# Attention's layer norm in five reloads of 4, 4, 8, 8 and 8 tiles, made by ScalarE and GpSimd, with TensorE multiplying the identity ahead of it

## The edit

The reload is cut at tiles 4, 8, 16 and 24, and the norm's statistics, root, inverse and shift are taken once per reload. ScalarE and GpSimd share the normalising by a list of makers; VectorE normalises no tile. VectorE takes the statistics of a part before it inverts the part ahead of it, and copies the first batch's Gram matrix ahead of the last part's aggregates. TensorE, once GpSimd has issued the experts' last addition, multiplies the identity by itself 20 times into a bank whose content the first link overwrites.

```diff
+RELOADS = ((0, 4), (4, 8), (8, 16), (16, 24), (24, 32))
...
-        quarter = TILES // 4
-        for n, landed in enumerate(reloaded):
-            sp.dma_start(X[:, n * quarter:(n + 1) * quarter, :],
-                         dst[n * quarter * P:(n + 1) * quarter * P, :].rearrange("(i p) d -> p i d", p=P)
+        for (first, end), landed in zip(RELOADS, reloaded):
+            sp.dma_start(X[:, first:end, :],
+                         dst[first * P:end * P, :].rearrange("(i p) d -> p i d", p=P)
                          ).then_inc(landed, 16)
...
+    MAKERS = "apap" * 2 + "apappapp" * 3
+    WARM = 20
...
     def gpsimd(pool):
+        pool.sem_inc(late, 1)
+        for n, (first, end) in enumerate(RELOADS):
+            pool.wait_ge(ln_ready, n + 1)
+            for i in range(first, end):
+                if MAKERS[i] == "p":
+                    pool.tensor_scalar(f[:, i, :], X[:, i, :], rstd[:, i:i + 1], shift[:, i:i + 1],
+                                       ALU.mult, ALU.add).then_inc(normed["p"], 1)
...
+        def measure(n):
+            first, end = RELOADS[n]
+            dve.wait_ge(x_loaded[n], 16)
+            for i in range(first, end):
+                dve.bn_stats(stats[:, i, :], X[:, i, :]).then_inc(measured, 1)
+
+        def aggregate(n):
+            first, end = RELOADS[n]
+            dve.wait_ge(measured, end)
+            for i in range(first, end):
+                dve.bn_aggr(moments[:, i, :], stats[:, i, :]).then_inc(aggregated, 1)
+
+        def invert(n):
+            part = slice(*RELOADS[n])
+            dve.wait_ge(std_done, n + 1)
+            dve.reciprocal(rstd[:, part], rstd[:, part]).then_inc(inverse, 1)
+            dve.wait_ge(inverse, n + 1)
             dve.scalar_tensor_tensor(out=shift[:, part], in0=moments[:, part, 0], scalar=-1.0,
                                      in1=rstd[:, part], op0=ALU.mult,
                                      op1=ALU.mult).then_inc(ln_ready, 1)
 
-        dve.wait_ge(ln_ready, 4)
-        for i in range(TB, TILES):
-            dve.tensor_scalar(f[:, i, :], X[:, i, :], rstd[:, i:i + 1], shift[:, i:i + 1],
-                              ALU.mult, ALU.add).then_inc(f_second, 1)
...
-        take_gram(0)
+        last_part = len(RELOADS) - 1
+        measure(0)
+        aggregate(0)
+        for n in range(1, last_part + 1):
+            measure(n)
+            invert(n - 1)
+            if n == last_part:
+                take_gram(0)
+            aggregate(n)
+        invert(last_part)
         link_copy(0, 0)
         link_copy(0, 1)
...
         root(0)
-        act.wait_ge(ln_ready, 2)
-        normalise(0, TB // 2)
+        normalise(0)
         root(1)
+        normalise(1)
+        root(2)
         take_turned(0)
-        normalise(TB // 2, 3 * TB // 4)
+        normalise(2)
         take_turned(1)
-        normalise(3 * TB // 4, TB)
-        for g in range(2, NB):
+        root(3)
+        normalise(3)
+        take_turned(2)
+        take_turned(3)
+        root(4)
+        normalise(4)
+        for g in range(4, NB):
             take_turned(g)
...
+        pe.wait_ge(late, 1)
+        for _ in range(WARM):
+            pe.matmul(psum[:, CHAIN, 0:P], ident[:], ident[:], start=True, stop=True)
...
-                pe.wait_ge(f_first if tile < TB else f_second, tile % TB + 1)
+                by = MAKERS[tile]
+                pe.wait_ge(normed[by], MAKERS[:tile + 1].count(by))
```

More of the change, by code:

```diff
@@ L1762, in attention @@
     mix = sb("mix", [P, BATCH, DM])
+    MAKERS = "apap" * 2 + "apappapp" * 3
+    WARM = 20
+    assert RELOADS[-1][1] == TILES == len(MAKERS)
     loaded = sem("loaded")
-    chain = sem("chain")
+    late = sem("late")
+    measured = sem("measured")
+    aggregated = sem("aggregated")
     std_done = sem("std_done")
+    inverse = sem("inverse")
     ln_ready = sem("ln_ready")
-    f_first = sem("f_first")
-    f_second = sem("f_second")
+    normed = {by: sem(f"normed_{by}") for by in "ap"}
     turned = sem("turned")
@@ L1875, in scalar, with root, normalise @@
     def scalar(act):
-        def root(h):
-            part = slice(h * TB, (h + 1) * TB)
-            act.wait_ge(chain, 2 * TB * (h + 1))
+        def root(n):
+            part = slice(*RELOADS[n])
+            act.wait_ge(aggregated, RELOADS[n][1])
             act.activation(rstd[:, part], moments[:, part, 1], ACT.Sqrt, bias=eps[:]).then_inc(std_done, 1)
[L1881 to L1884, removed]
+        def normalise(n):
+            act.wait_ge(ln_ready, n + 1)
+            for i in range(*RELOADS[n]):
+                if MAKERS[i] == "a":
+                    act.activation(f[:, i, :], X[:, i, :], ACT.Identity, bias=shift[:, i:i + 1],
+                                   scale=rstd[:, i:i + 1]).then_inc(normed["a"], 1)
         def take_turned(g):
@@ L2029, in build @@
             room = room_of(nc, rest, early, E, FF, DM, TILES)
-            reloaded = [nc.alloc_semaphore(f"reloaded{n}") for n in range(4)]
+            reloaded = [nc.alloc_semaphore(f"reloaded{n}") for n in range(len(RELOADS))]
             home_2 = {"f_at": lambda i: room["f"][:, i, :], "f_T": room["f_T"], "psum": room["psum"]}
```

## The program it belongs to

```python
x = x + _L0_attn_a_ref(_layernorm(x, axis=-1), ...)      # a state-space mixer
x = x + _L0_ffn_ref(_layernorm(x, axis=-1), ...)         # eight experts, tokens chosen by each expert
x = x + _L0_attn_b_ref(_layernorm(x, axis=-1), L0_attn_b_wq, L0_attn_b_wk, L0_attn_b_wv, L0_attn_b_wo)
x = x + _L0_ffn_ref(_layernorm(x, axis=-1), ...)         # the experts again

def _L0_attn_b_ref(x, wq, wk, wv, wo):
    Q = jnp.einsum('bne,de->bnd', x, wq)
    K = jnp.einsum('bne,de->bnd', x, wk)
    V = jnp.einsum('bne,de->bnd', x, wv)
    energy = jnp.einsum('bnd,bne->bde', K, V)
    context = jnp.einsum('bnd,bde->bne', Q, energy)
    context = context * jnp.asarray(math.sqrt(3.0 / D), dtype=context.dtype)
    return jnp.einsum('bnd,ed->bne', context, wo)
```

## Baseline

| what | value |
|---|---|
| time, median of 3 runs | 815.0 us (813.37 to 817.38) |
| span of the profiled execution | 811.7 us |
| TensorE matmul busy | 613.8 us (76%) |
| GpSimd busy | 605.4 us (75%) |
| VectorE busy | 560.7 us (69%) |
| ScalarE busy | 506.0 us (62%) |
| mean granted TensorE clock | 0.875 |

### One profiled run, no edit

The page is one execution under the profiler, slowest core; times in us unless marked ns, Lnnn a source line. Parts: engine busy times, 40 slices in busy tenths (PEclk is TensorE's granted clock), DMA queues, the critical chain, the costliest instruction groups (busy, mean ns, idle before and its releaser), DMA issues. The chain is left out here.

```text
span 811.7 us, 11414 instructions
## 1 busy us (share of the span) xinstructions
PE 613.8 (76%) x3747; PEld 460.3 (57%) x3747; DVE 560.7 (69%) x1014; ACT 506.0 (62%) x1020; POOL 605.4 (75%) x428
## 2 busy tenths in 40 slices
PE   7859999799997999967868726999443861589842
PEld 5427667487674876756657515766333750457531
DVE  5488989899898998999989588232116569822210
ACT  2478999787987889978896485433113369122400
POOL 6069999989999899998989382778860035378875
PEclk9969999799998999989999955999785995589967
DMA  5065855647455575655552093533334004153332
GB/s 158 10 203 159 253 190 158 216 158 248 168 193 179 169 234 169 191 199 201 198 182 104 2 280 85 156 36 41 40 28 108 1 1 110 25 150 43 40 37 26
DMA packets 71131, 104.52 MB, mean 129 GB/s; under 512 B 15545, under 2 KB 49122, under 8 KB 71074
## 3 DMA queue, kind: packets, MB, share of 16 engines
q1 hardware_dynamic: 59122, 93.58, 36.4%
q0 software_dynamic: 11264, 8.66, 8.0%
q10 hardware_dynamic: 688, 1.57, 0.7%
HBM read 90.12 MB, written 13.63 MB: 128 GB/s over the span
## 5 line engine op out<-in xcount | busy, mean ns | idle before, releaser
L415 POOL TENSOR_TENSOR product<-state,c_all 128x1024 f32<-128x1024 f32 x128 | 301.6, 2393 | 18.3 <-DVE state L734 14.4
L946 PE MATMUL m_psum<-ident,product 128*128 128x128 f32 x1024 | 138.1, 281 | 10.7 <-DVE state L734 5.7
L946 PEld LDWEIGHTS m_psum<-ident,product 128*128 128x128 f32 x1024 | 118.5, 145 | 32.8 <-issue 14.9
L734 DVE TENSOR_TENSOR_SCAN state<-decay,carry,m_psum 128x1024 f32<-128x1024 f32 x56 | 129.5, 2336 | 6.8 <-issue 4.1
L734 DVE TENSOR_TENSOR_SCAN state<-decay,m_psum 128x1024 f32<-128x1024 f32 x56 | 125.9, 2276 | 8.7 <-PE m_psum L970 3.3
L526 ACT ACTIVATE drive_T<-dtu_T,b_T 128x128 f32<-128x128 f32 x416 | 130.0, 393 | 1.2 <-PE m_psum L970 1.1
L548 ACT ACTIVATE decay<-dt,decay_rate 128x1024 f32<-128x1024 f32 x112 | 126.6, 1142 | 5.7 <-DVE state L734 4.1
L1460 ACT ACTIVATE f_f_T<-f_psum,f_b_T 128x512 f32<-128x512 f32 x64 | 44.0, 687 | 134.8 <-PE f_psum L1719 134.8
L1401 POOL DMA_INDIRECT f_got<-f_table,f_tokens x64 | 65.4, 1021 | 56.8 <-DVE f_tokens L1570 40.7
L840 PE MATMUL m_psum<-xn_T,w_tap 128*128 128x512 f32 (+2 forms) x128 | 69.4, 656 | 16.9 <-DVE dt L679 15.2
L970 PE MATMUL m_psum<-ident,drive_T 128*128 128x128 f32 x544 | 72.6, 277 | 9.2 <-DVE state L734 8.9
(11 more groups left out here) (261 smaller groups left out, 1074.9 us busy)
## 6 DMA issues: line engine op xcount, KB each, us to landing
c_all<-cb_dram SPq DMA_DIRECT2D x128, 512.0 KB, 4.2
b_all<-cb_dram SPq DMA_DIRECT2D x16, 512.0 KB, 5.1
f_table<-f_rows SPq DMA_DIRECT2D x2, 2176.0 KB, 12.3
X<-in_L_attn_a_x SPq DMA_DIRECT2D x4, 512.0 KB, 7.3
f_w_raw<-in_L_ffn_fc2s SPq DMA_DIRECT2D x1, 2048.0 KB, 17.8
between<-f_f SPq DMA_DIRECT2D x1, 2048.0 KB, 9.4
X<-between SPq DMA_DIRECT2D x4, 512.0 KB, 6.0
out<-f_f SPq DMA_DIRECT2D x1, 2048.0 KB, 9.4
```

The costliest lines, as they stand in the source:

```text
L415: pool.tensor_tensor(product[:, n % RING, :], state[:, n % RING, :], c_all[:, n % RING, :], ALU.mult).then_inc(product_ready, 1)
L734: dve.tensor_tensor_scan(state[:, n % RING, :], flat(pair(n)) if alone else decay[:, n % RING, :], lone_drive[:, made(n, "lone") % LONES, ...
L946: last = pe.matmul(psum[:, Y + i // BT, i % BT * P:(i % BT + 1) * P], product[:, n % RING, i * P:(i + 1) * P], ident[:], start=(s == 0 and ...
```

## Expected

The kernel was taken as bound by a chain, not a busy engine: VectorE waits for the reload, TensorE for normalised tiles. 5 us on the path gave 815.0 - 5 = 810.0 us, range 806.5 to 813.5.

## On the chip

Change in run time: -0.56%.

The changed kernel takes 810.82 us (median of 6 runs, 807.88 to 812.16) beside 814.31 us for the kernel before on the same chip. The ratio is 0.9944 with an interval of 0.9924 to 0.9964: faster by 814.31 x 0.0056 = 4.6 us (2.9 to 6.2); the two medians by themselves lie 3.5 us apart. The profiled execution took 811.1 us and has a span of 809.4 us.

What follows compares the result with a forecast made beforehand.

Steps and rivals of the forecast that it cites:

- the clock under the first tiles: TensorE's first tiles: the twenty multiplies end before the first tile and the clock stays up; 0.35 us a tile against 0.53.
- The earlier first tile: Start of the norm: halved first reload about 0.9 us earlier, four-tile statistics; first normalise at about 617.1, 3.9 us earlier.
- The last part decides: End of the 32 tiles: VectorE's last shift near 628.3, GpSimd's five tiles 2.2 us, third product from 636.05 to about 631.
- Later stages only shift: Stages behind the first batch's third product: they only move earlier, so the 5 us on the path carries through to 810.0 us.
- The rival: TensorE's tiles: gaps between small parts hold its clock at half; not faster, at about 818 us; chance of slower 0.06.

## Afterwards

### Why the prediction was right in its sum and wrong in two of its steps

The forecast was 810.0 us, 5 us less than before; the changed kernel took 810.82 us beside 814.31 us (ratio 0.9944, 0.9924 to 0.9964: 4.6 us less), and 809.77 us beside 815.14 us in a later set of runs (ratio 0.9931, 0.9911 to 0.9951: 5.6 us less). Sign and size were right. Of the path, two steps were not: the clock under the first tiles, and the part of the load that decides.

**The main cause of the gain** is that TensorE gets normalised tiles earlier and, from the ninth on, without the two pauses for ScalarE that it had before (0.23 and 0.31 us), through the small first reloads, the norm per part and the sharing of the normalising between ScalarE and GpSimd; the multiplies of the identity add nothing that these runs show. With the multiplies taken out and all else kept, the kernel took 809.48 us beside 814.40 us (ratio 0.9929, 0.9900 to 0.9957). Counted from the issue of the reload, the third small product of the first batch, which TensorE makes right behind the last of its 32 tiles, came at 24.64 us before, at 21.82 and 20.26 us in two executions of the changed kernel, and at 20.13 us without the multiplies.

**The parts of the gain.** With the norm left in halves of sixteen tiles and the normalising shared, the twenty multiplies kept, the third product came at 23.52 us, 1.1 us earlier than before, at 811.91 us in all. With the norm per eight tiles as well it came at 22.79 us, another 0.7 us, at 811.22 us in all. The two reloads of four tiles bring the rest, 1.0 us in one execution and 2.5 us in the other. This split rests on one trace per kernel, and the clock rose at 4.3, 5.5 and, in the changed kernel, 8.4 and 5.0 us after the first tile, which moves the third product too. By the times the sharing weighs more: with it and the norm in halves the kernel took 811.91 us beside 815.14 us (ratio 0.9960, 0.9943 to 0.9978), 3.3 us of the 5.6 us that the changed kernel gained in the same set. The intervals overlap, so how the gain divides is not shown.

**The earlier first tile: right.** Forecast was a first normalise 3.9 us earlier; it began 5.14 us after the issue instead of 9.55, 4.4 us earlier. The halved first reload landed 2.79 us after the issue instead of 4.03, 1.2 us earlier where 0.9 was forecast.

**The clock: a step that failed.** The prediction let the multiplies end before the first tile and expected the clock to stay up. They ran from 604.33 to 611.37 us, TensorE then idled for 6.46 us, the granted clock fell to half at about 616.0 us, and the first tile came at 617.84 us. So the tiles began at half clock, as in the kernel before (0.50 from 617 to 622 us there), and in that execution the clock rose only 8.4 us later. The Trainium skill, in "TensorE: Matmul & The Clock Gate", section "What's actually happening", says of the clock gate that "the default state is throttled, and activity releases the throttle". The trace agrees with that: 0.50 after the idle stretch, and about 1.00 (0.98 from 626 us on) once TensorE had worked. The same section says that the number of slow multiplies at the start differs from run to run of one kernel. The trace agrees here too: eleven tiles began at half clock in the first execution and seven in the second, where the rise came about 5.0 us after the first tile.

**Why that step cost little.** With 48 multiplies in place of 20 the clock stayed at 1.00 through all the tiles, and yet the third product came at 20.18 us, no earlier than the 20.13 us of the kernel without any multiplies, and the whole took 810.17 us. TensorE at full clock waited three times, 2.9 us in all, for normalised tiles, the last time for the ninth. That tile hangs on the third reload and VectorE's chain behind it: in both these kernels and in the second execution of the changed one, it came 4.9 us after VectorE's first work on that reload, and the third product another 8.7 us later, 13.6 us in all, whatever the clock had been under the first eight tiles. In the first execution of the changed kernel these 13.6 us were 14.67: there the clock rose only after eleven tiles, TensorE was the limit, and VectorE waited 2.16 us for it, and not 1.09, before it could copy the first Gram matrix. So of the 1.6 us between the two executions the late clock took 1.1 us, and the third reload, which landed 7.15 us after the issue and not 6.67, took 0.5 us.

**VectorE's waits.** In the changed kernel VectorE inverts a part behind the statistics of the next, which waited 1.75 us for the third reload in the first profile. With the inverse put first, TensorE had no pause ahead of the fifth tile, but the third product came at 20.10 us, where the kernel without the multiplies and with the changed kernel's order had 20.13. The third reload came later in the first of these (7.08 us after the issue, 6.52 in the other), and from there to the third product it took 13.02 us and not 13.61; so some tenths of a microsecond may lie in the order, and no time shows them.

**"The last part decides": near in number, wrong as a step.** The last shift was forecast to end 628.3 - 611.41 = 16.9 us after the issue and ended at 17.64 and 16.27 us; GpSimd took 2.17 us for its five tiles, as forecast (2.2). But TensorE did not wait for this part in either execution: GpSimd had finished at 632.06 and 629.31 us, and TensorE came to the last tile, one of GpSimd's, only at 633.55 and 630.63 us, 1.5 and 1.3 us later. What decided in the second execution was the third reload and the full-clock run from the ninth tile on, and in the first the late clock as well. The forecast of 631 - 611.41 = 19.6 us after the issue for the third product (20.26 and 21.82 measured) came as near as it did in part by luck, since another part of the load set it.

**"Later stages only shift": not quite.** From the third product to the first step of the experts' search it took 30.91 us before, 30.91 and 30.19 us in the two executions of the changed kernel, each with a dip of the clock to half for some 3 us on the way (653 to 656 us before), 30.19 us with 48 multiplies and 29.86 us with the norm in four parts of eight, both with such a dip, and 29.4 us in the kernels with no multiplies, with the inverse first and with halves, whose traces show none. So 0.5 to 1.5 us go with the dip. Whether the change has a part in that stays open.

**The rival** was that gaps hold the clock at half and make the kernel slower. The gaps came and the clock was late in one execution, but that took 1.1 us up to the third product, where 2.8 us of gain were left, and never all of it.

### What to carry to other kernels

Where a stage waits for one large load, the first pieces should be small, and the chain that turns a piece into work for the next engine should run per piece; the pieces behind come later for it, and here the third of them set the end. Multiplies meant to hold TensorE's clock up have to end close to the first real one: a pause of 1.07 us left the clock up here, one of 6.46 us did not. Before adding them, ask whether the engines that feed TensorE could keep up with the full clock at all. For the first eight tiles here they could not, and with the clock up all along nothing was won.

### What was not expected of the hardware

- A semaphore that GpSimd increments behind its last additions was seen by TensorE at 604.33 us, while three of those four additions still lay ahead (605.03, 606.89 and 608.74 us, 1.55 us each): the increment did not wait for the indirect transfers ahead of it. A signal placed there fired about 6 us before GpSimd's record of the last of them ended (608.74 + 1.55 = 610.29 us).
- The same kernel saw its clock rise 8.4 us after the first tile in one execution and about 5.0 us in another. The pause ahead of the fifth tile differed too (1.14 and 0.52 us); one pair does not show that the pause is the reason, and in two kernels whose TensorE had no pause there (the inverse first, and the norm in four parts of eight) the clock rose 5.5 us after the first tile.
- Cutting the first reload in two delays what lies behind it: the tiles from the ninth on were ready for their statistics 5.84 us after the issue before, and 7.15 and 6.67 us after it in two executions of the changed kernel. With the reload back in four pieces and the norm in halves it was 5.84 us again, and the other three kernels with five pieces had 6.52, 6.58 and 7.08 us.
